# Cross-attention and table-weight FFN on 8 cores: the opening of the loop reordered, with score steps 8 and 9 and their maxima ahead of the first score pair

**Trace summary.** One profiled execution on the slowest core, in us unless ns is written; L12 is line 12 of the kernel. 1 busy time (PEld: TensorE's weight loads), 2 busy tenths in 40 slices (PEclk: granted clock), 3 DMA queues, 4 the chain that ended last, 5 costly groups with the idle time before them and its releaser, 6 DMA issues.

```text
span 300.3 us, 6162 instructions; the slowest of 8 cores (294.0 to 300.6 us)
## 1 busy us (share of the span) xinstructions
PE 276.7 (92%) x2456; PEld 143.5 (48%) x2456; DVE 197.2 (66%) x333; ACT 149.1 (50%) x221; POOL 76.2 (25%) x112
## 2 busy tenths in 40 slices
PE   8989589879899999989799998699899999999996
PEld 3455235233435333333233333244788855888765
DVE  6689688977797958956899866751355471344411
ACT  1363445747487767678697889456411111111100
POOL 7384202211162124482144321141113000000000
PEclk9999959999999999999999999789999999999999
DMA  4849965872569573799568672521122000000001
GB/s 127 225 111 281 333 151 94 261 229 94 173 149 286 204 248 65 189 323 302 172 210 282 201 241 102 176 80 37 22 72 96 11 2 35 35 3 0 2 35 36
DMA packets 23132, 42.75 MB, mean 142 GB/s; under 512 B 4716, under 2 KB 6964, under 8 KB 23104
## 3 DMA queue, kind: packets, MB, share of 16 engines
q1 hardware_dynamic: 16384, 27.73, 29.1%
q0 software_dynamic: 5024, 13.69, 16.5%
q10 hardware_dynamic: 1696, 0.94, 1.0%
HBM read 16.84 MB, written 2.51 MB: 64 GB/s over the span
## 4 chain that ended last, share of the span: by engine, by line
PE 53%; DVE 7%; issue 7%; SPq 5%; DMA 5%; ACT 1%; POOL 0%; ACTq 0%; DVEq 0%
PE ps_j L1172 10%; PE ps_u L1331 9%; PE ps_d L1348 8%; PE ps_g L1331 8%; PE ps_o L1240 5%; DMA spread<-words 5%; PE ps_s L1180 4%; PE ps_t L1180 3%; SPq L417 2%; DVE mx L904 2%; SPq L481 2%; PE ps_s L1155 2%; PE ps_s L1150 1%; DVE onehot L915 1%; PE ps_g L1348 1%
## 5 line engine op out<-in xcount | busy, mean ns | idle before, releaser
L759 ACT ACTIVATE probs<-ps_t 128x1024 f32<-128x1024 f32 x64 | 65.4, 1023 | 36.3 <-PE ps_t L1180 35.5
L904 DVE TENSOR_REDUCE mx<-ps_s 128x2 f32<-128x1024 f32 x64 | 76.6, 1218 | 7.2 <-PE ps_s L1180 7.0
L1172 PE MATMUL ps_j<-onehot,diag 128*32 128x512 fp8e4 (+1 forms) x976 | 65.1, 388 | 6.2 <-DVE onehot L915 5.0
L915 DVE TENSOR_SCALAR onehot<-spread,bits 128x1024 uint32<-128x1024 uint32 (+1 forms) x66 | 49.3, 783 | 14.6 <-DMA spread<-words 9.2
L766 ACT ACTIVATE w<-ps_j 128x512 f16<-128x512 f32 (+1 forms) x61 | 36.2, 594 | 9.2 <-PE ps_j L1172 8.1
L1172 PEld LDWEIGHTS ps_j<-onehot,diag 128*32 128x32 f16 x976 | 20.9, 97 | 40.1 <-issue 18.5
L576 POOL DMA_DIRECT2D idx_sb<-idx x33 | 20.8, 632 | 66.4 <-ACT words L434 66.3
L1240 PE MATMUL ps_o<-probs,vt 128*17 128x512 f32 x256 | 35.1, 624 | 0.0
L809 ACT ACTIVATE sil<-ps_g,scales 128x256 f32<-128x256 f32 (+1 forms) x22 | 10.4, 473 | 49.4 <-PE ps_g L1331 46.2
L1180 PE MATMUL ps_t<-qs,ks 64*128 64x512 f32 x128 | 29.1, 451 | 4.7 <-DMA qs<-mt 3.1
L1331 PE MATMUL ps_u<-xt,w 128*128 128x256 f16 (+1 forms) x264 | 32.4, 273 | 1.1 <-DVE hf L1114 1.1
(11 more groups left out here) (142 smaller groups left out, 240.4 us busy)
## 6 DMA issues: line engine op xcount, KB each, us to landing
spread<-words SPq DMA_DIRECT2D x64, 256.0 KB, 4.5
idx_sb<-idx POOLq DMA_DIRECT2D x32, 256.0 KB, 4.7
qs<-qp SPq DMA_DIRECT2D x12, 128.0 KB, 3.9
ks<-kp SPq DMA_DIRECT2D x12, 128.0 KB, 3.3
xn<-x SPq DMA_DIRECT2D x2, 512.0 KB, 6.8
cm<-ctx SPq DMA_DIRECT2D x2, 512.0 KB, 7.6
num<-o_sb SPq DMA_DIRECT2D x32, 32.0 KB
rows<-x POOLq DMA_DIRECT2D x4, 256.0 KB, 3.8
```

The lines of the kernel that those rows point to most:

```text
L759: act.activation(probs[:, g % 2, 2 * pp:2 * pp + 2, :], ps_t[:], ACT.Exp, scale=0.25).then_inc(exp_done, 1)
L904: dve.tensor_reduce(mx[:, s % 2, col:16:8], place_of(("step", b, n)), X, ALU.max).then_inc(ring_out, 1)
L915: ins = dve.tensor_scalar(onehot[:, k % 2, t, :, 0:n], half, (3, 1)[t], bits16[:].bitcast(U32), (ALU.logical_shift_left, ALU.logical_shift ...
L1172: ins = pe.matmul(look_place(n)[Q * g:Q * g + Q, 0:wide], diag[:, part, e, :], ones[:, e // 2:2 * wide:2], start=e == 0, stop=e == LQ - 1)
```

**Timings so far.**

| | us |
|---|---|
| median of 3 runs (lowest, highest) | 305.6 (304.62, 306.6) |
| the profiled execution | 302.6 |
| its span, slowest core | 300.3 on the page, 300.6 as the first to the last instruction |
| its span, all cores | 294.0 to 300.6 |
| mean granted clock of TensorE, by core | 0.976 to 0.988 |
| TensorE busy | 276.7 (92%) |
| VectorE busy | 197.2 (66%) |
| ScalarE busy | 149.1 (50%) |
| TensorE's share of the chain that ended last | 53% |
| TensorE waiting for one-hots in the lookups | 6.4 |
| TensorE waiting for the rows of the maxima | 3.8 |

**Computes.**

```python
# x: (16, 256, 512), ctx: (16, 256, 512), mask: (16, 1, 512), all ones as drawn
q = Wq @ layernorm(x) + bq;  k = Wk @ ctx + bk;  v = Wv @ ctx + bv      # 16 heads of 16 rows
dot = q^T k / 4                                # (b, 16, 512, 512)
dot = m * dot - (1 - m) * 1e6                  # m = mask_t * mask_s
x = x + (softmax(dot) * m) @ v
y = layernorm(x)
gate = y @ lut[gate_idx].T;  up = y @ lut[up_idx].T        # 512 -> 1376, a table of 16 values
x = x + (silu(gate) * up) @ lut[down_idx].T                # 1376 -> 512
```

**Modification.** Steps 8 and 9 join the entries ahead of the loop, and `FIRST_STEPS`, what each turn makes, begins at step 10 and makes one step a turn for longer. The second half of V is projected ahead of the loop, into `ps_o`, in place of blank matmuls (`keep_warm(KEEP)`), and the pieces of the second Q are moved. The sync queue waits for the rows of the first maxima (`max0_in`) before it loads the next x and context and the stacks; so does GpSimd before it spreads the mask. The cuts of the second K and Q go to GpSimd. The lookups begin at turn 0 and not 2, with three doubled turns and not five. K of the next batch is made before Q. The first FFN normalisation comes two turns earlier, and its two halves stand in two turns.

```diff
-FIRST_STEPS = ((8,), (9,), (10,), (11, 12), (13, 14), (15,), (16,), (17,), (18, 19), (20,), (21,), (22,), (23, 24))
+FIRST_STEPS = ((10,), (11,), (12,), (13,), (14,), (15,), (16,), (17,), (18, 19), (20,), (21,), (22,), (23, 24))
-V_LATE = 3
-NEXT_JOBS = {9: "q", 11: "k", 13: "v", 19: "v", 23: "q", 25: "k"}
+NEXT_JOBS = {9: "k", 11: "q", 15: "v", 19: "v", 23: "k", 25: "q"}
+STACK_TURNS = (4, 5)
-TWICE = (53, 55, 57, 59, 61)
-LOOK_TURN = sorted(TWICE + tuple(range(2, 63)))
+TWICE = (57, 59, 61)
+LOOK_TURN = sorted(TWICE + tuple(range(0, 63)))
...
-            + [("ks", 0, 1), ("max", 0, 0), ("qs", 0, 1)])
+            + [("ks", 0, 1), ("max", 0, 0), ("qs", 0, 1), ("step", 0, 8), ("step", 0, 9)])
...
-HELD = [("k", 0, 1), ("v", 0, 0), ("q", 0, 1)]
+HELD = [("k", 0, 1), ("v", 0, 0), ("v", 0, 1), ("q", 0, 1)]
...
-    return (LOOK_TURN[2 * k - 3] + 1 + t) if k > 1 else 1 + k + k * t
+    return (LOOK_TURN[2 * k - 3] + 1 + t) if k > 1 else t
... sync queue
+            sp.wait_ge(max0_in, 32)
             sp.wait_ge(hold_done, len(HELD))
             load_rows(1)
+            load_context(1, 1)
             stack(0, 2, 0)
...
-                    if turn == 0:
+                    if turn == STACK_TURNS[b]:
                         stack(b, 3, b * TURNS)
-                    if turn == V_LATE + 1 and not last:
-                        filled(sp, ("v", 0, 1))
-                        load_context(1, 1)
... GpSimd
+            for k in range(FIRST_GROUPS, FIRST_GROUPS + IDXS - 1):
+                load_indices(k)
+            mask_values(0, 0, 0)
+            pool.wait_ge(max0_in, 32)
             pool.wait_ge(mrow_out, 16 * (2 * MASKS + B))
             for s in (2, 3):
                 spread_mask(pool, 0, s)
-            for k in range(FIRST_GROUPS, FIRST_GROUPS + IDXS):
-                load_indices(k)
-            mask_values(0, 0, 0)
+            load_indices(FIRST_GROUPS + IDXS - 1)
+            for cuts, name in enumerate("kq"):
+                cut_low(pool, (name, 0, 1), 2 + cuts)
+            mask_values(0, 0, 1)
... VectorE
             take_max(0, 0)
-            take_v(0, 0, 0)
+            for half in range(2):
+                take_v(0, 0, half)
+            for t in range(2):
+                hot(0, t)
+            cut_high(("k", 0, 1), 2)
             take_rows(0, 0, 1, "q")
-            for cuts, name in enumerate("kq"):
-                cut_high((name, 0, 1), 2 + cuts)
-                cut_low(dve, (name, 0, 1), 2 + cuts)
+            maxima(0, 8)
+            maxima(0, 9)
+            cut_high(("q", 0, 1), 3)
...
-                    if m == 23 and last:
-
+                    if m == 21 and last:
                         f_norm(0, 0)
-                    if m == 24 and last:
-                        parts(0, 0)
+                    if m in (22, 23) and last:
+                        parts(0, 0, m - 22)
... TensorE
-            for n, e in enumerate(FIRST):
+            for e in FIRST:
                 fill(e)
                 if e == ("k", 0, 0):
                     project(*HELD[0]).then_inc(hold_done, 1)
                 if e == ("mask", 0, 0):
-                    keep_warm(KEEP[0])
+                    project(*HELD[3], pieces=(1,))
                 if e[0] == "step" and e[2] in (1, 2, 3, 4):
                     ins = project(*HELD[1], pieces=(e[2] - 1,))
                     if e[2] == 4:
                         ins.then_inc(hold_done, 1)
-                if e[0] == "step" and e[2] in (5, 6):
-                    ins = project(*HELD[2], pieces=(2 * e[2] - 9,))
-                    if e[2] == 6:
-                        ins.then_inc(hold_done, 1)
-            keep_warm(KEEP[1])
-            pe.wait_ge(hold_out, len(HELD))
+                if e[0] == "step" and e[2] in (5, 6, 7):
+                    project(*HELD[2], pieces=(e[2] - 5,))
+                if e == ("max", 0, 0):
+                    project(*HELD[2], pieces=(3,)).then_inc(hold_done, 1)
+                    project(*HELD[3], pieces=(3,)).then_inc(hold_done, 1)
+            pe.wait_ge(hold_out, 3)
```

More of the change, by code:

```diff
@@ L54 @@
 SEL_AT = {"q": (SEL2, SEL1 - 4), "k": (SEL2 - 2, SEL1)}
-WARM, KEEP = 26, (3, 5)
+WARM = 26
 EXTRA = 3
@@ L106, in entries_of @@
         made.append(("max", b + s // 4, s % 4))
-    if b == 0 and m == V_LATE:
-        made.append(("v", 0, 1))
     if m in NEXT_JOBS and not last:
@@ L375, in place_of @@
         if e in HELD:
-            return (ps_t[:, 0, :], ps_j[:], ps_t[:, 1, :])[HELD.index(e)]
+            return (ps_t[:, 0, :], ps_j[:], ps_t[:, 1, :], ps_o[:])[HELD.index(e)]
         at = 2 * (PLACE[e] % RINGS)
@@ L473, in stack @@
                 half, g2 = s // 2, s % 2
-                for which, name in enumerate("kq" if b == 0 else "qk"):
+                for which, name in enumerate("kq"):
                     dst, parts = {"q": (qs, QPART), "k": (ks, KPART)}[name]
@@ L515, in body @@
                 for turn in range(TURNS):
-                    if turn == 0:
+                    for j in range(REPS, -(-GROUPS // 2)):
+                        if spread_turn(j) == b * TURNS + turn:
+                            spread_words(sp, j)
+                    if turn == STACK_TURNS[b]:
                         stack(b, 3, b * TURNS)
-                    if turn == V_LATE + 1 and not last:
-                        filled(sp, ("v", 0, 1))
-                        load_context(1, 1)
                     if turn in (2, 10, 18, 26):
                         gather(b, turn // QTURNS)
-                    if turn == 14 and not last:
+                    if turn == 15 and not last:
                         stack(b + 1, 0, b * TURNS + QTURNS)
@@ L526, in body @@
                         stack(b + 1, 1, b * TURNS + 2 * QTURNS)
-                    if turn == 18 and last:
+                    if turn == 17 and last:
                         load_group(0)
@@ L530, in body @@
                         stack(b + 1, 2, b * TURNS + 3 * QTURNS)
-                    for j in range(REPS, -(-GROUPS // 2)):
-                        if spread_turn(j) == b * TURNS + turn:
-                            spread_words(sp, j)
             batches(body)
@@ L666, in body @@
                         load_tm(b, par)
-                    if turn == 7 and not last:
+                    if turn == 8 and not last:
                         inv_std(b + 1)
-                    if b == 0 and turn == V_LATE + 1:
-                        mask_values(0, 0, 1)
                     if turn % QTURNS == 0 and (b > 0 if turn == 0 else not last):
@@ L678, in body @@
                     if not last and NEXT_JOBS.get(turn - 1) == "v":
[L679 to L682, removed]
+                        mask_values(b + 1, 1 - par, (turn - 1) // (TURNS // 2))
+                    if not last and turn - 2 in NEXT_JOBS and NEXT_JOBS[turn - 2] in "kq":
+                        which = "kq".index(NEXT_JOBS[turn - 2])
+                        cut_low(pool, ("kq"[which], b + 1, turn // (TURNS // 2)), b * 4 + 4 + 2 * (turn // (TURNS // 2)) + which)
                     if turn in (26, 27, 29):
                         (send_inverse, spread_inverse, store_rows)[(26, 27, 29).index(turn)](b, 0)
-                    if turn == 24 and last:
+                    if turn == 22 and last:
                         f_inv_std(0)
@@ L767, in body @@
                                        ACT.Copy).then_inc(look_out, 1)
-                    if not last and m - 1 in NEXT_JOBS and NEXT_JOBS[m - 1] in "qk":
-                        which = "qk".index(NEXT_JOBS[m - 1])
-                        raise_part(("qk"[which], b + 1, m // (TURNS // 2)))
+                    if not last and m - 1 in NEXT_JOBS and NEXT_JOBS[m - 1] in "kq":
+                        which = "kq".index(NEXT_JOBS[m - 1])
+                        raise_part(("kq"[which], b + 1, m // (TURNS // 2)))
                     for k in range(FIRST_GROUPS, GROUPS):
@@ L781, in _ @@
             take_stack(("qs", 0, 0))
+            take_stack(("ks", 0, 0))
+            for k in range(3):
+                make_words(act, k)
             raise_part(("k", 0, 1))
-            take_stack(("ks", 0, 0))
-            for k in range(4):
-                make_words(act, k)
+            make_words(act, 3)
             make_diagonals()
@@ L788, in _ @@
             max_rows(act, 0)
+            take_stack(("qs", 0, 1))
             raise_part(("q", 0, 1))
-            take_stack(("qs", 0, 1))
             act.wait_ge(blank_out, 16)
@@ L1041, in f_norm, with parts @@
                 dve.tensor_scalar(ve[:], f_mv[:, :, 1], EPS, 2.0 ** -22, ALU.add, ALU.mult).then_inc(f_var_rdy, 1)
-            def parts(n, par):
+            def parts(n, par, t):
                 dve.wait_ge(f_rstd_rdy, n + 1)
                 wait(dve, turned, n * GTT)
[L1047 to L1054, removed]
+                dve.tensor_scalar(xs[:, t % 2, :], xg[:, par, t, :], f_mv[:, t, 0:1], rstd[:, t:t + 1],
+                                  ALU.subtract, ALU.mult).then_inc(xs_rdy, 1)
```

(25 more changed lines are left out.)

**Forecast.** TensorE was taken to set the end once the loop over pairs runs. Gains of 2, about 3, 2.5 and 1 us made 8.5, less 2 given back: 305.6 - 6.5 = 299.1; predicted 299.0 us, range 294.5 to 303.5.

**Outcome.** The changed kernel takes 293.0 us (median of 4 runs, 291.27 to 293.52), the kernel before 305.1 on the same chips (302.57 to 306.6).

A forecast was written before the change was run, and what follows sets the result against it.

The forecast's parts named there:

- the sum: Gains of 8.5 us in the opening and first turns, less 2 given back: 305.6 - 6.5 = 299.1 us.
- First pair 2 us earlier: Ahead of the loop: rows of the first maxima land near 34, so TensorE's first pair starts near 35, not 37.08.
- the hold of x, the context and the stacks: Before the first pair: holding these transfers back lets the first maxima's rows land near 34 us, instead of about 6 after issue.
- 3 us less work in the loop: Second V projection, 2.05 us, and two score steps of about 0.6 us each go ahead of the loop.
- 2.5 us from the clock: First turns: a gap below a microsecond mostly avoids the low clock; 2.5 counted of 5 us lost over 15 us.
- 1 us from K before Q: Next batch's projections: K first spares Q's 1.54 us wait for the normalised rows; 1 us counted.
- 2 us given back: First turns: x, context, stacks and spread words queue together, with less time until one-hots and step 16; costs 2 us.
- the stacks or the third spread: Strongest counter-case: they land late, PE stalls 6 to 8 us around turns 4 to 8, about 307 us; slower by over 1%: 0.06.

**Why the prediction was wrong.**

The direction was right and the size was not: 299.0 us with a range of 294.5 to 303.5 was forecast, 293.0 was measured, 12 us below the kernel before where 6.5 had been summed.

- **The step that failed: the sum ends with the opening.** It counted the first pair, the first turns and one projection, and nothing of the loop behind them, though the diff also moves the lookups, the sync queue's order and the FFN normalisation. With these loop changes put back and the opening kept, the kernel took 298.1 us, ratio 0.984, 5.3 us less than the 303.4 of the kernel before in its session: near the 6.5 of the sum. The rest of the gain, 4.9 us of 9.6 in the mean span of the cores, is in the loop. **The main cause of the outcome is therefore two halves**: TensorE's work and waits taken out of the opening (4.7 us, of which the V projection is the largest part), and two stalls on one-hots taken out of the loop (4.9 us). TensorE's waits for one-hots, on the mean of the cores, are 5.6 us before, 6.2 with the loop changes put back, and 1.4 in the changed kernel.
- **The stalls in the loop.** At the boundary of the batches the one-hots waited up to 4.6 us, on most cores over 2 us, for spread words that stood in the sync queue behind stacks and outputs; turns 32 to 40 took 20.4 us before and 18.0 after. In the last turns both halves of the first FFN normalisation, 3.3 us of VectorE, stood ahead of a one-hot, and TensorE waited 2.0 us for it; with the normalisation put back alone the kernel took 295.5 us, 2.6 us more of mean span. Both waits could be read in the trace before: 6.4 us of TensorE's waits in the table of the profile were for one-hots, and the sum had no term for them.
- **First pair 2 us earlier: right in size (37.05 to 34.99 us, mean of the cores), and the hold of x, the context and the stacks does what was said of the rows.** They land 3.0 us after their issue, against about 6 before. By the Trainium skill, DMA: Bandwidth & Descriptors, section "Issuing engines are not separate DMA queues", transfers of all engines interleave on the same 16 DMA engines; the traces agree: without the hold ScalarE's small rows took 5.2 us on the mean, with the load of x issued by another engine 0.7 to 0.9 us behind them. But the hold is not needed for the time: without it the kernel took 292.0 us and the first pair came at 35.5, since with it TensorE waits for the second Q stack instead.
- **3 us less work in the loop: right for V, wrong for the steps.** With the second V projection put back in the loop the kernel took 296.3 us. The turns come 2.0 us later in its traced execution, as counted; the mean span of all its executions is 3.3 us longer, and the cause of the other 1.3 is open. With steps 8 and 9 put back it took 292.4 us, no loss: ahead of the loop they delay TensorE's first pair from 33.0 to 35.0 us, since they wait for the second Q stack and the first pair does not.
- **2.5 us from the clock: not borne out.** The sum took the gap ahead of the first pair for the cause. With blank matmuls in the gap in the kernel before, the time stayed (ratio 1.004), and on the core that was read the clock still fell after turns 0 and 1, in which TensorE was busy about half of the time. What keeps the clock up from 35 to 50 us is that lookups begin at turn 0 (mean 0.97, against 0.80 with lookups from turn 2), and the kernel with the lookups put back took 294.6 us, 0.3 us more of mean span, which is within the scatter of single executions. What the clock is worth by itself no run isolates.
- **1 us from K before Q: right.** Put back, it costs 1.2 us of mean span, and TensorE waits 1.3 us for the normalised rows again, against 0.1.
- **2 us given back: right in size, but not in where it comes from.** The lead falls from 4.6 us at turn 5 to 2.4 at turn 8. With the opening alone it does not fall (5.1 and 4.9 us), so the loop changes bring it: two lookups made early (with them put back turn 8 comes 1.7 us sooner), and the rows of the second quarter's maxima, for which TensorE waits 2.2 us on the mean of the cores, against 0.8 before and 0.9 with the opening alone. It was not the stacks or the third spread, as forecast.

That the sum for the opening came near its measured gain is in part luck: 2.5 us were counted for the clock, which no run bears out, and 2 us were given back, which the opening alone does not lose. What carried the time out of the range was the part that had no term.

**What to carry to other kernels.**

Where a diff touches a queue or a schedule all along a loop, read the trace for every stall that the moved instruction could end, not only where the change is largest: here the table of waits had 6.4 us for one-hots, and half of the gain was there. In a queue that one engine issues in order, a small urgent transfer is late because of what stands ahead of it, and either an earlier place or fewer neighbours is enough; undoing one of the two alone showed nothing here, so such pairs are to be tried together. Work moved out of a full loop into a stretch that waits anyway paid in full (V, 2.05 us of work and at least 2.0 us of time), while work that itself waits for a late input, put ahead of the thing that was ready, only traded one wait for another (steps 8 and 9).

**What the runs showed of the hardware.**

TensorE's granted clock fell without a long gap ahead of it: on one core of the kernel with 17 blank matmuls TensorE was busy 2.00 of 2 us, then 1.06 and 1.11 of 2, and the mean clock of the next two stretches of 2 us was 0.59 and 0.56, between the lower level of 1.2 GHz (0.5) and the upper one, before it stood at 1.00 again.

A lower clock need not cost much: the kernel with lookups from turn 2 has a mean clock of 0.80 over 35 to 50 us and not 0.97, with VectorE busy 12.9 of these 15 us, and a mean span only 0.3 us longer. That VectorE sets the pace there was not tested by itself.

A small transfer is slowed by large ones that another engine issues just behind it: the rows of the first maxima landed 5.2 us after their issue with the load of x issued 0.7 to 0.9 us behind them and the context after it, and 3.0 us where these were held back until the rows were in (means of the cores; GpSimd's mask rows were held back with them).
